# Eight late row scatters placed one behind each of eight units' output scatters

## The edit

Before, all eight late scatters and the read of the staged rows were issued in step 14 of the closing order, ahead of that step's output scatter. Now late scatter i is issued in step 15 + i, right behind the output scatter of unit 12 + i, and the read of the staged rows in step 22. The four late columns are turned in steps 29, 33, 37 and 40 (28, 32, 36 and 40 before).

```diff
+SPREAD = 15
+
@@ next_unit(u)
         if LAG_SORTED < u <= UNITS + LAG_SORTED:
             p["sorted_out"](u - LAG_SORTED - 1)
+        if 0 <= u - SPREAD < 2 * LATE_TOKENS:
+            p["late_scatter"](u - SPREAD)
+            if u - SPREAD == 2 * LATE_TOKENS - 1:
+                p["late_stage"]()
@@ closing(u)
         elif 10 <= u < 15:
             p["late_places"](u - 10)
-            if u == 14:
-                for i in range(2 * LATE_TOKENS):
-                    p["late_scatter"](i)
-                p["late_stage"]()
-        elif u in (28, 32, 36, 40):
-            p["late_column"](u // 4 - 7, maxs.take())
+        elif u in (29, 33, 37, 40):
+            p["late_column"]((u - 28) // 4, maxs.take())
```

## The computation

```python
# _L1_ffn_ref
h = jnp.mod(x_flat[:, :TOP_K].sum(axis=1).astype(jnp.int32), E)      # E = 8
sel = jnp.stack([h, jnp.mod(h + 1, E)], axis=1)                      # two experts per token
def step(acc, params):
    e, W1e, b1e, W2e, b2e = params
    w = jnp.any(sel == e, axis=1).astype(x.dtype) / TOP_K
    y = jnp.maximum(x_flat @ W1e + b1e, 0.0) @ W2e + b2e
    return (acc + w[:, None] * y, None)
```

## The kernel as it stood

| what | value |
|---|---|
| time, median of 3 | 1448.8 us (1447.81 to 1448.93) |
| the profiled execution's own time / its span | 1457.86 us / 1456.1 us |
| PE / DVE / ACT / POOL busy | 87% / 84% / 71% / 47% |
| `sorted_up` L1251 and `sorted_down` L1266, share of the chain that ended last | 3% and 2% |
| `sorted_out` L2507 on POOL | 46 scatters, 1071 ns mean |
| late scatters L2501 on POOL | 8, from 1374.6 to 1384.4 us, median 1066 ns |
| last matmul of a unit starts | 1443.36 us |

### Profiler output for the unedited kernel

The page is one execution under the profiler, slowest core; times in us unless marked ns, Lnnn a source line. Parts: engine busy times, 40 slices in busy tenths (PEclk is TensorE's granted clock), DMA queues, the critical chain, the costliest instruction groups (busy, mean ns, idle before and its releaser), DMA issues.

```text
span 1456.1 us, 22817 instructions
## 1 busy us (share of the span) xinstructions
PE 1268.5 (87%) x8430; PEld 504.1 (35%) x8430; DVE 1217.8 (84%) x1532; ACT 1029.6 (71%) x1826; POOL 679.3 (47%) x777
## 2 busy tenths in 40 slices
PE   4755789889977996889699999999999999999986
PEld 2211334333443443333222222222222222223986
DVE  5899889898989874665899999999999999963744
ACT  5542588678737833633379998999899988898554
POOL 3989869977978864633432003000200004430564
PEclk7776889999988998999789999999999999999988
DMA  7332222222322302440132115100010000011123
GB/s 230 98 89 81 66 80 88 78 68 95 97 63 80 92 24 68 100 93 11 37 95 46 31 31 85 23 2 3 2 24 3 2 2 2 27 35 43 32 67 116
DMA packets 83610, 84.15 MB, mean 58 GB/s; under 512 B 15530, under 2 KB 59051, under 8 KB 83499
## 3 DMA queue, kind: packets, MB, share of 16 engines
q1 hardware_dynamic: 80356, 77.21, 20.5%
q0 software_dynamic: 2496, 5.13, 1.1%
q10 hardware_dynamic: 646, 0.36, 0.1%
HBM read 66.45 MB, written 16.23 MB: 57 GB/s over the span
## 4 chain that ended last, share of the span: by engine, by line
PE 48%; DVE 27%; issue 8%; POOL 8%; ACT 6%; DMA 1%; another core or an unknown queue 1%; DVEq 0%; ACTq 0%; POOLq 0%
DVE mx L2002 14%; PE PS L1181 13%; PE PS L1169 8%; PE PS L870 5%; PE PS L1133 5%; PE PS L879 4%; DVE D L1755 3%; PE PS L1251 3%; PE PS L1266 2%; DVE PS L1728 2%; PE PS L822 2%; POOL D L2234 2%; DVE PS L1747 1%; POOL D L2253 1%; ACT D L1380 1%
## 5 line engine op out<-in xcount | busy, mean ns | idle before, releaser
L1567 ACT ACTIVATE aa<-PS 128x512 f32<-128x512 f32 x1024 | 551.7, 598 | 58.4 <-PE PS L1169 46.3
L2002 DVE TENSOR_REDUCE mx<-PS 128x2 f32<-128x1024 f32 x480 | 551.8, 1218 | 10.0 <-PE PS L1133 7.7
L1181 PE MATMUL PS<-aa,D 128*32 128x256 f32 x4096 | 321.4, 391 | 1.5 <-ACT aa L1567 0.6
L1169 PE MATMUL PS<-D 54*128 54x512 bf16 x1024 | 214.9, 390 | 10.7 <-ACT aa L1567 8.5
L1133 PE MATMUL PS<-D 51*128 51x512 bf16 x960 | 192.8, 385 | 11.5 <-DVE mx L2002 10.3
L2371 POOL CAST n<-nm 16x128 bf16<-16x128 f32 x15 | 4.2, 282 | 358.0 <-ACT nm L1549 358.0
L879 PE MATMUL PS<-xnT,f_w 128*128 128x512 f32 x288 | 159.5, 648 | 6.4 <-ACT HB L1407 5.6
L1407 ACT ACTIVATE HB<-PS 128x512 f32<-128x512 f32 x144 | 84.1, 595 | 106.7 <-PE PS L879 100.0
L870 PE MATMUL PS<-HB,f_w 128*128 128x512 f32 x288 | 146.7, 619 | 5.9 <-DVE GO L1830 5.9
L1181 PEld LDWEIGHTS PS<-aa,D 128*32 128x32 f32 x4096 | 84.3, 108 | 193.7 <-issue 152.6
L2241 POOL TENSOR_TENSOR D<-D 128x1024 f32<-128x1024 f32 x48 | 112.8, 2351 | 43.4 <-DVE D L1755 43.0
(11 more groups left out here) (434 smaller groups left out, 1718.7 us busy)
## 6 DMA issues: line engine op xcount, KB each, us to landing
D<-bc SPq DMA_DIRECT2D x128, 256.0 KB, 3.6
GB<-gd SPq DMA_DIRECT2D x32, 256.0 KB, 4.5
D<-sq SPq DMA_DIRECT2D x8, 384.0 KB, 5.6
xs<-zero SPq DMA_DIRECT2D x1, 2944.0 KB, 21.7
f_w<-in_L_ffn_experts_w SPq DMA_DIRECT2D x1, 2048.0 KB, 9.4
f_w<-in_L_ffn_experts_w SPq DMA_DIRECT2D x8, 256.0 KB, 4.6
aa<-in_L_ffn_W SPq DMA_DIRECT2D x8, 256.0 KB, 3.3
D<-in_L_ffn_W SPq DMA_DIRECT2D x8, 256.0 KB, 3.7
```

What stands on the lines that cost most here:

```text
L1169: e.matmul(take_exp(s + hh), KS[64 * hh:64 * hh + 54, p, 128 * kb:128 * kb + 128], QP[64 * hh:64 * hh + 54, qc % 2, p, :], start=True, sto ...
L1181: t = e.matmul(PS[32 * j:32 * j + 32, 7, cs], va[:, kb, 9 * h:9 * h + 32], Pt[K % 3][:, 512 * j + 256 * n:512 * j + 256 * n + 256], start= ...
L1567: e.activation(Pt[K % 3][:, c:c + 512], bank((s + hh) % 3), ACT.Exp).then_inc(S("e_free"), 1)
L2002: e.tensor_reduce(mx4[:, G % 2, :, pair, b, c:c + 1], max_banks(m), AX.X, ALU.max).then_inc(freed(m)[0], 1)
```

## Measured

The kernel now needs 0.62% more time.

| | before | after |
|---|---|---|
| time, median of 5 | 1448.65 us (1444.47 to 1448.93) | 1457.16 us (1454.90 to 1460.02) |
| profiled execution's own time / span | 1457.86 / 1456.1 us | 1454.90 / 1453.2 us |
| start of unit 16 up to start of the last down projection | 1375.08 to 1443.36: 68.3 us | 1376.57 to 1440.27: 63.7 us |

The change makes the kernel slower: the ratio is 1.0062 with a 95% interval of 1.0046 to 1.0077, which is 9.0 us (6.7 to 11.2); the medians lie 8.5 us apart. The two profiled executions say the opposite, 1457.86 us before and 1454.90 us after.

A forecast was written before the change was run, and what follows sets the result against it. PE was taken to set the pace of the closing experts at 1.79 us a unit. A new loss of about 9.4 us against 12.1 gave some 2.5 us in favour: 1446.5 us, range 1440 to 1454.5.

The forecast's parts named there:

- the loss to be won: PE, units 19 to 23 of the closing experts: four units took 19.25 us instead of 7.1, 12.1 us lost.
- the new wait: PE at unit 29, before the first late column: ready at 1398.3, staged rows near 1406, so 7.7 us idle.
- the strongest way to the other side: Slowdown long only in the profiled execution; little to win, some 7 us wait paid; slower by over 0.2%: 0.34.
- the low clock: PE's first unit behind the new wait: about 1.7 us lost, an estimate, if the clock is halved there.
- The price of the rival: Whole kernel if the slowdown is long only in the profiled execution: 1454 us; slower by over 0.2%: 0.34.

## Afterwards

### Why the prediction was wrong

**The main cause.** The kernel became slower by 9.0 us (ratio 1.0062, 1.0046 to 1.0077) because the eighth late scatter now leaves POOL 13 us later against the units on PE, and the read of the staged rows can only follow it: PE stands still for 5.8 to 7.0 us ahead of the first late column, and the slow matmuls at half clock behind that cost some 2 us more. With the late scatters put out two behind each of four units instead, the wait was 0.95 us and the kernel took 1447.5 us against 1447.3 us (ratio 1.0004, 0.9994 to 1.0014).

**The step that failed: the loss to be won.** The prediction took 12.1 us of the kernel before, where four units needed 19.25 us instead of 7.1, as a loss of the path to the end, took it as won by the change, and set the new wait against it. That loss belonged to one profiled execution. A second profile of the kernel before had none of it: from unit 16's up projection to the last down projection it took 56.1 us, where the first had taken 68.3 us, and it ran in 1448.3 us. The warning was there: the profiled execution had taken 1457.9 us, 9 us over the median of 1448.8 us. The prediction took the 12.1 us off that median, which did not contain them: none of the other executions of that kernel that were timed came above 1451.2 us. It named this possibility as the strongest way to the other side, but only as a rival. What caused the stretch is open: in the second profile the same block of scatters and the same 967.5 KB read ran beside a PE that was busy throughout, so neither brings it on alone; and in the first profile PE faltered from 1382.6 us on, some 4 us before the read was issued.

**The new wait: right in kind, somewhat too long.** The prediction counted fourteen steps on POOL from the first late scatter to the eighth, at 1.3 us each, then 9.5 us until the staged rows are there. Measured were fourteen steps of 1.32 us and then 8.0 us (8.4 us in the second profile). It put the wait at 7.7 us, where 5.8 and 7.0 us were measured, and the low clock at 1.7 us, where 1.8 and 2.0 us were: 9.4 us in all, against 7.6 and 9.0 us in the closing units of the two profiles and 9.0 and 8.1 us in the two sets of timed runs. Had the 12.1 us been left out, this sum alone would have given 1458 us, against 1457.2 us measured; that it comes so near is partly luck, since the wait in it was 0.7 to 1.9 us too long.

**The price of the rival: too small.** It was given as 1454 us, some 5 us over the median, for a wait of some 7 us. It should have carried the full 9.4 us of the sum; the range, which ended just above that price at 1454.5 us, did not hold the measured 1457.2 us.

**What the kernel before had in hand.** In the second profile of it the eighth scatter started 8.1 us behind unit 16's up projection, at 1385.62; with 2.3 us to land and 5.7 us to read, an estimate from the changed kernel's rows, the staged rows were there near 1393.6. PE came to the first late column 12 units behind unit 16, at 1398.92, which left 5.3 us. The change moves the eighth scatter 13.0 us back against unit 16 and the column 1.8 us: 5.3 + 1.8 - 13.0 is a wait of 5.9 us, and 5.8 us was measured. Only the scatters cost: with the columns alone moved one step later the time was 1447.0 against 1447.3 us.

**A later column gives back little.** With the scatters as in the change and the first column two more steps later, the wait for the staged rows fell by 3.1 us (5.78 to 2.71 us), but two new waits of 0.69 us for ACT came in and more matmuls ran slowly. The closing units took 63.5 us from unit 16 on, against 63.7 and 65.1 us in the two profiles of the changed kernel and 56.1 us before. The kernel took 1453.3 us, still 0.44% over the kernel before.

### What to carry to other kernels

Compare the profiled execution's own time with the median of the timed ones before a row is taken as a loss; where they differ by as much as the loss in question, take a second profile or leave the loss out of the sum. When transfers that a later stage needs are spread over a queue that is already full, count the queue's steps to the last of them: the last one's start plus its landing and the read behind it, against the moment at which the consumer arrives, gives slack or wait. Of a wait that is moved, look at the whole path and not only at the wait: here 3.1 to 4.3 us less of one wait were worth 0.2 to 1.6 us of the path. Add to a wait on PE what the halved clock costs behind it where the rows show it halved: some 2 us here behind waits of 5.8 and 7.0 us, nothing visible behind 0.95 us.

### What the runs showed of the hardware

- One execution of an unchanged kernel lost 12.1 us in a single stretch in which PE took its matmuls a few at a time; none of the other executions of that kernel that were timed came above 1451.2 us. In it PE faltered while its granted clock was still 1.00 and the DMA share 0.15. The cause is open.
- Scatters of 128 rows left POOL every 1.26 to 1.33 us in most cases and up to 1.66 us now and then when it waited for nothing, 1.32 us on the mean of fourteen; one landed 2.3 to 2.4 us after its start.
- A read of 967.5 KB from DRAM, 1920 rows of 516 bytes, landed 5.7 to 6.1 us after its start. It did not slow PE in the second profile of the kernel before: PE was busy 5.00 of 5.00 us beside it at 1.00 clock, while the core's DMA engines moved 227 GB/s.
- Behind a wait of 0.95 us the clock stayed at full speed; behind waits of 5.8 and 7.0 us two groups of eight matmuls ran slower, and behind one of 2.7 us with another of 0.69 us after it three, at 1.40 to 2.07 us instead of 1.06 us.
